# Order of GpSimd's and VectorE's work on a group of rows, and the place of two output multiplications on TensorE

### What is the reference?

```python
def attn_layer(x, Wqkv, qs, ksc, Wo):
    b, n, _ = x.shape
    qkv = x @ Wqkv
    q, k, v = jnp.split(qkv, 3, -1)
    ...
    q = l2norm(q) * qs
    k = l2norm(k) * ksc
    freqs, scale = rotary_tables(n)
    cos, sin = (jnp.cos(freqs), jnp.sin(freqs))
    q = q * cos * scale + rotate_half(q) * sin * scale
    inv = 1.0 / scale
    k = k * cos * inv + rotate_half(k) * sin * inv
    out = local_attention(q, k, v)
    out = out.transpose(0, 2, 1, 3).reshape(b, n, INNER)
    return out @ Wo
...
for i in range(DEPTH):
    x = attn_layer(shift_tokens(x), Wqkv[i], q_scale[i], k_scale[i], Wo[i]) + x
    x = ffn_layer(shift_tokens(x), ln_g[i], ln_b[i], W1[i], b1[i], W2[i], b2[i]) + x
```

### What was edited?

On GpSimd a step now is: `own_rows` of q for the group two ahead, `root` for the group two ahead, `own_rows` of k for the group two ahead, `divide`. On VectorE `rope_sum_rows` and `scaled` of the next group stand at the start of a step and no longer at its end; `rotated` now works two groups ahead, its q part behind them and its k part behind `below_top`; both `norms` stand ahead of `top`. ScalarE squares q and k together, before it copies v. TensorE executes the first two tiles of `multiply_wo` behind the third projection of step 0 and no longer ahead of the second. Of the four pieces of the next layer's low weights GpSimd makes the last one step later. The number and the sizes of the operations stay the same.

```diff
@@ GpSimd, own_rows
-                if j == 0:
-                    pool.wait_ge(sq_out, 2 * g + 2)
-                    pool.wait_ge(turned_out, 2 * g + 2)
+                pool.wait_ge(sq_out, 2 * g + j + 1)
+                pool.wait_ge(turned_out, 2 * g + j + 1)
@@ GpSimd, sequence
+                    ahead2 = not (last and s >= NT - 2)
+                    nit2, ns2 = it + (s + 2) // NT, (s + 2) % NT
+                    if ahead2:
+                        own_rows(nit2, ns2, 0)
                     if s == 0 and not last:
                         copy_rows(it + 1)
-                    ahead = not (last and s == NT - 1)
-                    if ahead:
-                        if s == 2 and not first:
-
-                            pool.wait_ge(f_normed, NT * it)
-                        for j in range(2):
-                            own_rows(it + (s + 1) // NT, (s + 1) % NT, j)
                     if s == 1 and next_layer is not None:
                         for c in range(3):
                             low_weights(next_layer, c)
-                    if s == 1 and next_layer is not None:
+                    if s == 2 and next_layer is not None:
                         low_weights(next_layer, 3)
-                    if not (last and s >= NT - 2):
+                    if ahead2:
                         root(g + 2, s)
+                        own_rows(nit2, ns2, 1)
                     divide(g)
@@ VectorE, sequence
                     if ahead:
                         for j in range(2):
-                            rotated(nit, ns, j)
+                            rope_sum_rows(g + 1, (s + 1) % NT, j)
+                            scaled(g + 1, (s + 1) % NT, j)
                     if s == 2 and not first:
                         ffn_normed(f)
                     if ahead2:
-                        norms(g + 2, s, 0)
+                        rotated(nit2, ns2, 0)
+                        for j in range(2):
+                            norms(g + 2, s, j)
...
                     for j in range(2):
                         top(g, j)
                     for j in range(2):
                         below_top(g, j)
-                    if ahead2:
-                        norms(g + 2, s, 1)
+                    if s == 1 and not last:
+                        low_rows(it + 1)
                     if s == 3 and not first:
                         ffn_product(f, 1)
                         ffn_product(f, 2)
+                    if ahead2:
+                        rotated(nit2, ns2, 1)
                     for j in range(2):
                         row_sum(g, j)
                     for j in range(2):
                         row_inverse(g, j)
-                    if ahead:
-                        for j in range(2):
-                            rope_sum_rows(g + 1, ns, j)
-                            scaled(g + 1, ns, j)
@@ ScalarE, sequence
                     if ahead2:
-                        square(g + 2, s, 0)
+                        for j in range(2):
+                            square(g + 2, s, j)
                         take_v(it + (s + 2) // NT, (s + 2) % NT)
...
-                    if ahead2:
-                        square(g + 2, s, 1)
@@ TensorE, sequence
                     if ahead:
                         project(nit, ns, 0)
                     turn_rows(g, 0, later)
-                    if s == 0 and not first:
-                        multiply_wo(f, range(2))
...
                     turn_rows(g, 1)
                     if ahead:
                         project(nit, ns, 2)
+                    if s == 0 and not first:
+                        multiply_wo(f, range(2))
                     if before:
                         turn_probs(g - 1, g)
                     scores(g, s)
```

More of the change, by code:

```diff
@@ L599, in _ @@
             pool.memset(q_diag[:], 0.0).then_inc(diag_cleared, 1)
-            for j in range(2):
-                own_rows(0, 0, j)
             for s in range(2):
                 root(s, s)
+                for j in range(2):
+                    own_rows(0, s, j)
             sequence(0, first=True)
@@ L921, in sequence @@
                     ahead, ahead2 = not (last and s == NT - 1), not (last and s >= NT - 2)
-                    nit, ns = it + (s + 1) // NT, (s + 1) % NT
+                    nit2, ns2 = it + (s + 2) // NT, (s + 2) % NT
                     if ahead:
                         for j in range(2):
-                            rotated(nit, ns, j)
+                            rope_sum_rows(g + 1, (s + 1) % NT, j)
+                            scaled(g + 1, (s + 1) % NT, j)
                     if s == 2 and not first:
@@ L935, in sequence @@
                             ffn_product(f, 0)
-                    if s == 1 and not last:
-                        low_rows(it + 1)
                     for j in range(2):
@@ L974, in _ @@
                 scaled(0, 0, j)
+            for j in range(2):
+                rotated(0, 1, j)
             sequence(0, first=True)
```

### What did one profiled run look like?

One profiled execution on the slowest core, in us unless ns is written; L12 is line 12 of the kernel. 1 busy time (PEld: TensorE's weight loads), 2 busy tenths in 40 slices (PEclk: granted clock), 3 DMA queues, 4 the chain that ended last, 5 costly groups with the idle time before them and its releaser, 6 DMA issues.

```text
span 2275.1 us, 56455 instructions
## 1 busy us (share of the span) xinstructions
PE 1879.1 (83%) x21280; PEld 1477.1 (65%) x21376; DVE 1802.9 (79%) x2825; ACT 1615.7 (71%) x2775; POOL 1570.0 (69%) x987
## 2 busy tenths in 40 slices
PE   5889876888788888789887888887898878888873
PEld 3455435777676777577676677775776766777762
DVE  6787747879779888788897798887888886988873
ACT  4676646778668777767786687777677866877760
POOL 3533218778778777868877787788778767877761
PEclk7999868999999999899999899998999998999996
DMA  2000101011101111111111011011111110110110
GB/s 72 3 2 1 30 28 34 23 36 31 52 24 40 42 32 49 35 35 34 30 39 51 25 40 42 23 58 29 38 37 30 36 54 26 39 42 22 36 34 23
DMA packets 56449, 77.26 MB, mean 34 GB/s; under 512 B 30184, under 2 KB 38440, under 8 KB 56360
## 3 DMA queue, kind: packets, MB, share of 16 engines
q1 hardware_dynamic: 56360, 76.26, 11.8%
HBM read 20.47 MB, written 2.10 MB: 10 GB/s over the span
## 4 chain that ended last, share of the span: by engine, by line
PE 45%; DVE 31%; issue 15%; ACT 6%; POOL 2%; DVEq 1%; SPq 0%; DMA 0%; ACTq 0%; POOLq 0%
PE score_ps L1517 7%; PE turn_ps L1472 7%; PE ffn_ps L1533 6%; DVE turned L858 6%; DVE rowsum L883 5%; DVE ready L867 4%; DVE ssq L842 3%; PE proj_ps L1456 3%; PE proj_ps L1457 3%; PE proj_ps L1458 3%; DVE rowmax L872 3%; PE turn_ps L1482 3%; DVE probs L877 3%; PE ffn_ps L1345 2%; PE score_ps L1306 2%
## 5 line engine op out<-in xcount | busy, mean ns | idle before, releaser
L547 POOL TENSOR_TENSOR rnorm<-ssq_floor,minus_half 128x32 f32<-128x32 f32 x96 | 524.8, 5467 | 8.0
L556 POOL TENSOR_TENSOR unit<-unit,table 128x1024 f32<-128x1024 f32 x192 | 451.9, 2375 | 110.3 <-DVE turned L852 70.5
L1116 ACT ACTIVATE unit<-proj_ps 128x512 f32<-128x512 f32 x384 | 219.8, 599 | 312.4 <-PE proj_ps L1458 250.0
L842 DVE TENSOR_REDUCE ssq<-squares 128x16 f32<-128x1024 f32 x192 | 233.0, 1214 | 188.8 <-ACT squares L1123 188.8
L1472 PE MATMUL turn_ps<-ident,ready 128*128 128x128 f32 x1536 | 230.4, 298 | 182.8 <-DVE ready L867 174.9
L1472 PEld LDWEIGHTS turn_ps<-ident,ready 128*128 128x128 f32 x1536 | 194.1, 153 | 236.7 <-DVE ready L867 204.9
L852 DVE TENSOR_TENSOR turned<-unit,table 128x1024 f32<-128x1024 f32 x192 | 329.0, 1752 | 1.4
L1456 PE MATMUL proj_ps<-wqkv_hi,shift_lo 128*128 128x512 f32 x576 | 279.3, 485 | 6.4 <-issue 4.8
L562 POOL TENSOR_TENSOR probs<-probs,rrow 128x512 f32<-128x512 f32 x192 | 269.1, 1423 | 11.2 <-DVE rrow L888 11.2
L1140 ACT ACTIVATE q_diag<-turn_ps 64x512 f32<-64x512 f32 x384 | 227.1, 591 | 66.9 <-PE turn_ps L1472 62.3
L867 DVE TENSOR_TENSOR ready<-turned,rnorm 128x1024 f32<-128x1024 f32 x192 | 252.8, 1317 | 12.6 <-POOL rnorm L547 6.0
(11 more groups left out here) (144 smaller groups left out, 4094.1 us busy)
## 6 DMA issues: line engine op xcount, KB each, us to landing
v_odd<-v_even SPq DMA_DIRECT2D x96, 384.0 KB, 3.5
v_odd<-v_even SPq DMA_DIRECT2D x72, 128.0 KB, 3.4
gelu<-in_wqkv SPq DMA_DIRECT2D x14, 256.0 KB, 3.7
wo_s<-in_wo SPq DMA_DIRECT2D x6, 512.0 KB, 3.2
gelu<-in_wqkv SPq DMA_DIRECT2D x6, 512.0 KB, 3.8
f_shift<-xmid SPq DMA_DIRECT2D x24, 128.0 KB
f_shift<-xmid SPq DMA_DIRECT2D x24, 127.0 KB
w_s<-in_w SPq DMA_DIRECT2D x6, 384.0 KB, 3.9
```

Of the source, the lines that this page charges most:

```text
L547: pool.tensor_tensor(rnorm[:, s % 2], ssq_floor[:, s % 2], minus_half[:], ALU.pow).then_inc(rnorm_out, 1)
L556: pool.tensor_tensor(qk_rows(s, j), qk_rows(s, j), heads(row, H), ALU.mult).then_inc(own_out, 1)
L842: dve.tensor_reduce(ssq[:, s % 2, j * H:(j + 1) * H], squares[:, j], AX.X, ALU.add).then_inc(ssq_out, 1)
```

### What were the times without the change?

| what | value |
|---|---|
| median of three runs | 2271.52 us |
| the profiled execution, its own time | 2276.85 us |
| span of its trace | 2275.1 us |
| TensorE matmuls busy | 1879.1 us (83%) |
| VectorE (DVE) busy | 1802.9 us (79%) |
| ScalarE (ACT) busy | 1615.7 us (71%) |
| GpSimd (POOL) busy | 1570.0 us (69%) |
| `root`'s power, L547 on POOL | 5467 ns each, x96 |
| `own_rows`, L556 on POOL | 2375 ns each, x192 |
| `divide`, L562 on POOL | 1423 ns each, x192 |
| sum of squares, L842 on DVE | 1214 ns each, x192; 188.8 us idle before them, ended by ACT's squares |
| half-swapped product, L852 on DVE | 1752 ns each, x192 |
| `rope_sum_rows` L858, `scaled` L867 on DVE | 1212 ns and 1317 ns each, x192 |
| granted TensorE clock, mean | 0.927 of full speed |

### What was expected?

VectorE itself was to become the bound: 17.7 us of work plus 0.3 us of waits, 18.0 us a group against 18.8, so 0.8 x 96 = 77 us less. Forecast 2195 us, range 2140 to 2262 us.

### Did it help?

Change in run time: +3.6%.

The changed kernel takes 2349.45 us (median of 4 runs, 2347.41 to 2356.24) against 2270.52 us for the kernel before beside it (2267.5 to 2271.91): a ratio of 1.0355, with a 95% interval of 1.0329 to 1.038. It is 79 us slower. The span of the profiled execution went from 2275.1 to 2345.6 us.

What follows compares the result with a forecast made beforehand.

Steps and rivals of the forecast that it cites:

- The idle wait for ScalarE's squares: Step 0 of a turn, with the output multiplication in the chain: VectorE was said to stand idle 5.13 us for ScalarE's squares.
- the chain from score to score: VectorE's maxima to scaling, then TensorE's turning to next scores: said to set the pace, 75.1 us a turn, 18.8 a group.
- VectorE's own work before: VectorE's busy work in the kernel before, scaled from 91.90 of 104 us: 66.4 us a turn, 16.6 us a group.
- VectorE's loss beside GpSimd's products: VectorE's sum and scaling beside GpSimd's k product and `divide`: slowing put at 2.4 us a group instead of 1.3.
- The sum for a group: VectorE's time per group after the change: 17.7 us of work plus 0.3 us of waits, 18.0 us.
- 0.3 us of waits that stay: VectorE's waits per group said to remain after the change, added to its 17.7 us of work.
- TensorE's projections ahead of the output multiplication (Wo): TensorE, step 0: the change lets it project before multiplying by Wo, which lay in the chain during VectorE's 5.13 us wait.
- The turns that prepare weights: Turns preparing the next layer's weights: said to keep their long GpSimd wait, with nothing counted for them.
- The strongest way to the other side: VectorE's four sums and scalings each slowed 0.72 us, waits only moving to GpSimd's power: about 2335 us; slower given 0.13.
- Its second half: VectorE's waits only move to GpSimd's power, whose result now stands ahead of two of VectorE's steps; at most 2.2 us saved.

### Why was the prediction wrong?

I forecast 2195 us and a faster kernel; it takes 2349 us and is slower.

**The main cause.** The change moved VectorE's sums and scalings from beside GpSimd's power to beside its k product and its division, where each waits for the other. The sum takes 1815 ns instead of 1212 and the scaling 1778 instead of 1317. With powers of the same length in place of the two GpSimd products, which are left out of the computation, VectorE's operations went back to 1.2 us and the changed kernel took 2284.43 us, 65 us less. In the order before, the operations that were slowed (the swapped products, 1752 ns) stood ahead of a wait for ScalarE's squares; taking that slowing away with shorter powers, which also shortens GpSimd's sequence, gave only 23 us there (2247.80 us). So the slowing costs the changed kernel 65 us and cost the kernel before at most about 23: an estimate of 42 to 65 of the 79 us.

**The second cause.** The same move emptied the gap in which VectorE waits for the shifted rows of the feed-forward block. In the turns looked at they arrive 11.9 us after the residual in both kernels; VectorE's wait for them grew from 18.5 us to 134.2 us over the 24 turns. With the statistics behind the next step's sums and scalings the changed kernel took 2313.33 us, 36 us less; with short powers in place of GpSimd's k product and division as well, the same edit gave 49 us. The two causes are not a sum that has to give 79 us: against them stands the wait for the squares, which the change did remove.

**Point by point.**

- The idle wait for ScalarE's squares, which the change was to end: right. It went from 188.8 to 2.1 us. That the chain from score to score set the pace, so that the time would fall once the sum and the scaling were out of it, did not come out: the wait went, and the kernel got slower.
- VectorE's own work before, put at 66.4 us a turn or 16.6 us a group: a little high. It was scaled from a window of 104 us that is no whole number of turns; the turn itself has 64.90 us, 16.2 us a group.
- VectorE's loss beside GpSimd's products, put at 2.4 us a group instead of 1.3, so 1.1 more: right in size. Busy time rose by 109.4 us, 1.14 us a group. The rate of half a microsecond per microsecond was a mean of an alternation in which one operation waits for the whole of the other. In the mean of two turns, VectorE's busy time is 69.3 us, 17.3 us a group, against 17.7 us forecast.
- The sum for a group was 17.7 us of VectorE's work and "0.3 us of waits that stay", 18.0 us; the waits are the step that failed. VectorE is idle 9.1 us in a turn, 2.3 us a group, against 10.2 us before. I summed VectorE's work and took it for the time of a group, as if all its waits hung on the chain that was cut. The largest new one, 5.5 us a turn, stood in the kernel before as a gap that the moved operations filled, with 0.34 us of idle time left over; the 11.9 us between two rows of VectorE's timeline of the kernel before would have told it. Next to it stand VectorE's waits for the scores, 98.5 us in all against 56.4 before; 2.2 us of them in step 0 of the turn looked at.
- Because the idle time hardly fell, the added work of 1.1 us a group was not paid for out of waits but came on top: 3.5 us a turn more instead of 3.2 us less.
- TensorE's projections ahead of the output multiplication (Wo) were counted on to help end the wait for the squares in step 0. With the two Wo tiles put back ahead of the second projection the kernel took 2356.94 us, not clear of the changed kernel's 2349.45, and VectorE waited 2.2 us in all for the squares. So their place is not what ended that wait.
- The turns that prepare weights, for which nothing was counted: 87.8 to 90.0 us, five times, 11 us.
- The strongest way to the other side, all four sums and scalings slowed at 2335 us, named the main cause and came within 15 us of the time, but was given a chance of 0.13. Its second half was wrong: VectorE waited for the power only 5.0 us in all. And its terms were 2.9 us more and 2.2 us saved a group, where 1.1 us more and 0.3 us less idle were measured, so that its time came so close is in part luck.

What stays open: of the 49 us between short and long powers in the changed kernel (2235.85 and 2284.43 us), 39 us stand in the wait for the shifted rows. Their last transfer was issued 0.5 us faster in every run with short powers, and the rows were there 1.7 us earlier. How much comes from GpSimd's shorter sequence was not isolated. Long powers were not run in the kernel before, so the share of the slowing in the 79 us is known only within the bounds above.

### What carries over to other kernels?

Before operations are moved along one engine, look at what the other engines do at the new place: two elementwise operations of VectorE and GpSimd that each read two tiles from SBUF exclude each other here, while a reduction or a small power beside them costs nothing. Look also at what stood behind them at the old place: a transfer or a result of fixed delay that they covered shows up as idle time only once they are gone. And a bound from busy time is a floor, not a forecast: sum the waits that do not hang on the chain that is cut, and keep them. In an experiment that leaves work out, compare also the rows that the edit was not meant to touch: here a transfer became faster with it, and part of the saving came from there.

### What did the runs show of the hardware?

- The exclusion works both ways and by whole operations. A half of GpSimd's division takes 1.02 us alone and 2.0 us between VectorE's operations; VectorE's sum takes 1.17 to 1.22 us alone and 3.05 us behind the start of GpSimd's k product of 2.39 us.
- A power of GpSimd, whose tiles are small for its length, slows nothing: beside 2.43 and 3.85 us of powers of 13 and 9 columns, VectorE's sums and scalings take 1.18 to 1.23 us. A power of 32 columns takes 5.47 us, of 13 columns 2.45, of 8 columns 1.64, of one 0.82 as a mean.
- The transfer of 0.8 KB in `shift_rows` holds the issuing queue for 6.99 us behind two transfers of 128 and 127 KB, which are issued in 0.69 and 0.77 us. The timeline of SyncE's queue in the changed kernel:

```profile
1181.42 0.69 SPq L381 DMA_DIRECT2D f_shift<-xmid  x1
1182.15 0.77 SPq L382 DMA_DIRECT2D f_shift<-xmid  x1
1182.96 6.99 SPq L383 DMA_DIRECT2D f_shift<-xmid  x1
```

It takes 6.96 to 7.09 us in all 24 turns and is the larger part of the 11.9 us; in the three runs with short powers it took 6.45 to 6.60 us. The time belongs to the transfer before it. This is what the queues moved between 1170 and 1200 us, in slices of 0.75 us:

```profile
GB/s 0 0 0 0 0 0 11 0 0 0 0 0 0 0 0 0 0 175 14 14 17 18 18 16 16 16 15 16 211 229 240 33 0 0 71 235 219 0 0 0
```

The first transfer, 128 partitions onto themselves, is the slice at 175 GB/s (131 KB). The ten slices at 14 to 18 GB/s behind it move about 120 KB, nearly the 127 KB of the second, which takes 127 partitions one partition further. So the second transfer, and not the 0.8 KB one, is slow here. Why, and whether another split of it is faster, was not tried.
